# Row maxima of attention: split on GpSimd and moved through DRAM in place of a transposition on TensorE

**Trace summary.** One profiled execution on the slowest core, in us unless ns is written; L12 is line 12 of the kernel. 1 busy time (PEld: TensorE's weight loads), 2 busy tenths in 40 slices (PEclk: granted clock), 3 DMA queues, 4 the chain that ended last, 5 costly groups with the idle time before them and its releaser, 6 DMA issues. The chain is left out here.

```text
span 2177.3 us, 37712 instructions
## 1 busy us (share of the span) xinstructions
PE 2067.2 (95%) x10928; PEld 973.4 (45%) x10928; DVE 1656.5 (76%) x2591; ACT 1305.3 (60%) x2516; POOL 196.6 (9%) x414
## 2 busy tenths in 40 slices
PE   7999999999999999799999889999999999999897
PEld 4543333333333333588888443333333333333254
DVE  5358888888888885478778568888888888789153
ACT  2307777777777777433332217777777777677554
POOL 2100000000000000132232100000000000000055
PEclk9959999999999999999999978999999999999557
DMA  8611111121112110000000241111112111110001
GB/s 282 221 31 30 31 37 30 41 40 31 36 30 50 30 30 1 1 1 0 0 0 1 102 114 31 37 31 37 30 30 51 30 38 30 30 37 16 1 20 58
DMA packets 59402, 91.32 MB, mean 42 GB/s; under 512 B 13353, under 2 KB 28338, under 8 KB 59314
## 3 DMA queue, kind: packets, MB, share of 16 engines
q1 hardware_dynamic: 58354, 89.50, 17.0%
q10 hardware_dynamic: 960, 0.85, 0.1%
HBM read 59.37 MB, written 29.88 MB: 41 GB/s over the span
## 5 line engine op out<-in xcount | busy, mean ns | idle before, releaser
L830 DVE TENSOR_REDUCE minus_max<-psum 128x1 f32<-128x1024 f32 x1024 | 1207.0, 1219 | 183.7 <-PE psum L691 183.5
L803 ACT ACTIVATE scratch<-psum 128x512 f32<-128x512 f32 x2048 | 1067.8, 604 | 417.8 <-PE psum L737 406.5
L737 PE MATMUL psum<-q_stack,k_stack 50*128 50x512 f32 x2048 | 807.0, 475 | 21.8 <-ACT scratch L803 21.2
L691 PE MATMUL psum<-k_stack,q_stack 48*128 48x512 f32 x2048 | 694.3, 451 | 39.5 <-DVE minus_max L830 22.8
L720 PE MATMUL psum<-scratch,v_group 128*32 128x512 f32 x4096 | 566.2, 626 | 4.2
L691 PEld LDWEIGHTS psum<-k_stack,q_stack 48*128 48x128 f32 x2048 | 323.9, 194 | 521.3 <-DVE minus_max L830 416.8
L737 PEld LDWEIGHTS psum<-q_stack,k_stack 50*128 50x128 f32 x2048 | 342.3, 189 | 218.0 <-ACT scratch L803 200.5
L992 PE MATMUL psum<-expert_w_sb,scratch 128*128 128x256 f32 x1024 | 236.2, 382 | 0.1
L992 PEld LDWEIGHTS psum<-expert_w_sb,scratch 128*128 128x128 f32 x1024 | 189.8, 190 | 29.1 <-DVE scratch L1223 3.3
L671 POOL COPY v_group<-v_res 128x512 f32 (+1 forms) x32 | 19.5, 614 | 1403.1 <-PE psum L720 1350.2
L720 PEld LDWEIGHTS psum<-scratch,v_group 128*32 128x32 f32 x4096 | 83.4, 109 | 140.0 <-ACT scratch L803 71.0
(11 more groups left out here) (119 smaller groups left out, 1266.6 us busy)
## 6 DMA issues: line engine op xcount, KB each, us to landing
q_stack<-q_parts SPq DMA_DIRECT2D x384, 64.0 KB, 2.2
k_stack<-k_parts SPq DMA_DIRECT2D x192, 128.0 KB, 4.2
q_parts<-scratch SPq DMA_DIRECT2D x16, 1024.0 KB, 4.2
k_parts<-scratch SPq DMA_DIRECT2D x8, 1024.0 KB, 4.4
x_res<-in_x SPq DMA_DIRECT2D x8, 512.0 KB, 7.0
q_stack<-max_parts SPq DMA_DIRECT2D x256, 4.0 KB
out<-x_res SPq DMA_DIRECT2D x8, 512.0 KB, 2.9
expert_w_sb<-in_expert_w SPq DMA_DIRECT2D x2, 1024.0 KB
```

The lines of the kernel that those rows point to most:

```text
L691: ins = pe.matmul(m.psum[:, S_BANK + 2 * slot + kh, :], m.q_stack[rows, half_r % 4, pair, t * P:(t + 1) * P], m.k_stack[rows, half_r // 2 ...
L737: pe.matmul(m.psum[:, ST_BANK + i % ST_BANKS, :], m.k_stack[rows, r // 2 % 2, h // 2, s * P:(s + 1) * P], m.q_stack[rows, r % 4, h // 2, : ...
L803: act.activation(probs[s % P_SLOTS][:, h, :], m.psum[:, ST_BANK + i % ST_BANKS, :], ACT.Exp, scale=SCALE).then_inc(exp_done, 1)
L830: dve.tensor_reduce(minus_max[:, par, unit:unit + 1], banks, AX.XY, ALU.max, negate=True).then_inc(item_done, 1)
```

**Old kernel.**

| what | value |
|---|---|
| time, median of 3 runs | 2158.34 us (2154.88 to 2159.54) |
| the profiled execution: its time | 2179.29 us |
| the profiled execution: its span | 2177.3 us |
| TensorE, mean granted clock | 0.934 |
| PE, PEld busy | 2067.2 us (95%), 973.4 us (45%) |
| DVE busy | 1656.5 us (76%) |
| ACT busy | 1305.3 us (60%) |
| POOL busy | 196.6 us (9%) |
| DMA | 59402 packets, 91.32 MB; queue q1 17.0% of 16 engines |

**Task.**

```python
def _L0_attn_ref(x, mask, Wq, Wk, Wv, Wout):
    n, s, d = x.shape                       # 4, 1024, 256; 16 heads of 16
    scale = 1.0 / np.sqrt(DH).astype(np.float32)
    q = (x @ Wq).reshape(n, s, H, DH)
    k = (x @ Wk).reshape(n, s, H, DH)
    v = (x @ Wv).reshape(n, s, H, DH)
    attn = jnp.einsum('nqhd,nkhd->nqkh', q, k) * scale
    attn = jax.nn.softmax(attn, axis=-2)
    z = jnp.einsum('nqkh,nkhd->nqhd', attn, v).reshape(n, s, d)
    z = jnp.einsum('nqd,de->nqe', z, Wout)
    return x + z
...
x = x + _layernorm(_L0_attn_ref(_layernorm(x), ...))
x = x + _layernorm(_L0_ffn_ref(_layernorm(x), ...))     # mixture of 8 experts
x = x + _layernorm(_L1_attn_ref(_layernorm(x), ...))    # the same with one k and v for all heads
x = x + _layernorm(_L1_ffn_ref(_layernorm(x), ...))     # a DFT filter
```

**Change tried.** VectorE's split and TensorE's transposition of the maxima are taken out, and with them an item of the ring (18 become 17 in a half). GpSimd takes minus_max as it stands, queries on partitions, and splits it in two operations, for one pair of heads at a time: the first pair when the half begins, the second when its maxima are there, in the middle. SyncE's queue stores each pair's parts in DRAM (runs of 16 B) and loads them again, words 16 B apart, into two rows of the stack for each side. The next half's first transposed score matmul waits for all four loads.

```diff
@@ attention
-    MAX_LOADS = 16 * 2 * PARTS
+    MAX_LOADS = 16 * 2 * HPS
-        max_parts = ctx.enter_context(nc.sbuf_tensor(f"max_parts_{layer}", [UNITS, 2, PARTS, P], F32R))
+        max_parts = ctx.enter_context(nc.sbuf_tensor(f"max_parts_{layer}", [P, 2, HPS, QT, PARTS, 2], F32R))
@@ items of a half
-                if s == 5 and 0 <= n + 1 < HALVES:
-                    out.append((s, "max", None))
@@ sync
-                    sp.wait_ge(item_done, start_of(J, r) + max_item(r) + 1)
-                    for side in range(2):
-                        for s in range(PARTS):
-                            row = side * ROW_TILE + ROWS + s
-                            dst = m.q_stack[row:row + 1, (r + 1) % 4, :, :].bitcast(F32)
-                            sp.dma_start(dst.rearrange("o h (t q) -> o (h t) q", q=P),
-                                         max_parts[side * SIDE:(side + 1) * SIDE, nxt, s, :].bitcast(F32)
-                                         ).then_inc(max_loaded[nxt], 16)
-
+                    for pair in range(HPS):
+                        sp.wait_ge(max_split, HPS * (n + 1) + pair + 1)
+                        sp.dma_start(max_dram[nxt, pair, :, :, :].rearrange("(t q) s i -> q t (s i)", q=P),
+                                     max_parts[:, nxt, pair, :, :, :].bitcast(F32).rearrange("q t s i -> q t (s i)")
+                                     ).then_inc(max_stored[pair], 16)
+                        sp.wait_ge(max_stored[pair], 16 * (n + 2))
+                        for side in range(2):
+                            row = side * ROW_TILE + ROWS
+                            dst = m.q_stack[row:row + PARTS, (r + 1) % 4, pair, :].bitcast(F32)
+                            sp.dma_start(dst,
+                                         max_dram[nxt, pair, :, :, side].rearrange("q s -> s q"),
+                                         allow_slow_non_contiguous=True).then_inc(max_loaded[nxt], 16)
@@ gpsimd
-            with pool.Fori(1, GROUPS // 2) as J:
-                v_copy(J, 0)
-                v_copy(J, 1)
+            def period(J, r):
+                n = PER * J + r
+                static = isinstance(J, int)
+                if r % 2 == 0 and (not static or (n >= 2 and n // 2 + 1 < GROUPS)):
+                    pool.wait_ge(pv_done, n * KT)
+                    v_copy(J, r // 2 + 1)
+                if not static or 0 <= n + 1 < HALVES:
+                    par = (r + 1) % 2
+                    ge(pool, max_loaded[par], MAX_LOADS * (2 * J + (r + 1) // 2))
+                    for pair in range(HPS):
+                        count = HPS * (n + 1) + pair + 1
+                        pool.wait_ge(item_done, start_of(J, r) + pair * maxima_of_next(r))
+
+                        def of_pair(ap):
+                            return ap.rearrange("p (i h t) -> p i h t", i=2, h=HPS)[:, :, pair, :]
+
+                        high, low = (max_parts[:, par, pair, :, i, :].rearrange("p t i -> p i t") for i in range(PARTS))
+                        new = of_pair(minus_max[:, par, :])
+                        pool.tensor_tensor(high, new, m.zeros[:, 0:SIDE].rearrange("p (i t) -> p i t", i=2), ALU.add).then_inc(max_high, 1)
+                        pool.wait_ge(max_high, count)
+                        pool.tensor_tensor(low, new, high.bitcast(F32), ALU.subtract).then_inc(max_split, 1)
@@ tensor
-                if kind == "max":
-
-                    ins = pe.transpose(banks[0:UNITS, 0, 0:P], minus_max[:, half_r % 2, :], m.ident[:, :])
@@ vector, a unit
+                        if s == KT // 2 and unit < SIDE and not (isinstance(J, int) and n < 0):
+
+                            dve.wait_ge(max_split, HPS * (n + 1))
                         dve.tensor_reduce(minus_max[:, par, unit:unit + 1], banks, AX.XY, ALU.max,
                                           negate=True).then_inc(item_done, 1)
-                    elif kind == "max":
-                        par = (r + 1) % 2
-                        n = PER * J + r
-
-                        ge(dve, max_loaded[par], MAX_LOADS * (2 * J + (r + 1) // 2))
-                        row = banks[0:UNITS, 0, 0:P]
-                        chain.then(dve.tensor_copy(max_parts[:, par, 0, :], row))
-                        dve.tensor_tensor(max_parts[:, par, 1, :], row, max_parts[:, par, 0, :].bitcast(F32),
-                                          ALU.subtract).then_inc(item_done, 1)
@@ build
+    max_dram = nc.dram_tensor("max_parts", [2, HPS, HQ, PARTS, 2], F32).ap()
```

More of the change, by code:

```diff
@@ L152, in __init__ @@
         self.ones = sb("ones_row", [1, P])
+        self.zeros = sb("zeros", [P, HG * HQ // P // 2])
         self.psum = ctx.enter_context(nc.psum_tensor("psum", [P, 8, 512], F32))
@@ L195, in _ @@
             dve.memset(m.ones[:, :], 1.0)
+            dve.memset(m.zeros[:, :], 0.0)
             dve.memset(m.k_stack[32:64, :, :, :].bitcast(F32), 1.0)
@@ L513, in projection, with attention @@
     return {"gpsimd": gpsimd, "vector": vector, "run": run}
-def attention(nc, m, layer, stacks, nxt, loads=None):
+def attention(nc, m, layer, stacks, nxt, max_dram, loads=None):
     shared = layer == 1
@@ L538, in attention @@
         dve_steps = sem("dve_steps_att")
+        max_high, max_split = sem("max_high"), sem("max_split")
+        max_stored = [sem(f"max_stored{i}") for i in range(2)]
         probs = [m.scratch[:, i * HG * HQ:(i + 1) * HG * HQ].rearrange("p (h q) -> p h q", h=HG)
@@ L622, in ring, with out_at, maxima_of_next @@
             return [(s, kind, unit, base + i, (starts[r] + i) % 2) for i, (s, kind, unit) in enumerate(shape)]
-        def out_item(r):
+        def out_at(r):
             return [i for i, it in enumerate(items(r)) if it[1] == "out"][0]
-        def max_item(r):
-            return [i for i, it in enumerate(items(r)) if it[1] == "max"][0]
+        def maxima_of_next(r):
+            return len([it for it in items(r) if it[0] < KT // 2])
         block = ctx.enter_context(nc.Block())
@@ L661, in _, with v_copy @@
         def _(pool):
-            def v_copy(J, r):
-                ge(pool, pv_done, (2 * J + r - 1) * 2 * KT)
+            def v_copy(J, g):
                 if shared:
-                    b = (2 * J + r) // (GROUPS // B)
+                    b = (2 * J + g) // (GROUPS // B)
                     src = m.v[:, bass.ds(b * (GROUPS // B), 1), :, 0:DH].rearrange("p o t (h d) -> p (o t) h d", h=1)
@@ L669, in v_copy @@
                 else:
-                    src = m.v[:, bass.ds(2 * J + r, 1), :, :].rearrange("p o t (h d) -> p (o t) h d", h=HG)
-                pool.tensor_copy(m.v_group[:, r % 2, :, :, 0:DH], src).then_inc(v_ready, 1)
+                    src = m.v[:, bass.ds(2 * J + g, 1), :, :].rearrange("p o t (h d) -> p (o t) h d", h=HG)
+                pool.tensor_copy(m.v_group[:, g % 2, :, :, 0:DH], src).then_inc(v_ready, 1)
+            def period(J, r):
[17 more added lines that the diff above has]
+                        pool.tensor_tensor(low, new, high.bitcast(F32), ALU.subtract).then_inc(max_split, 1)
             v_copy(0, 0)
             v_copy(0, 1)
-            with pool.Fori(1, GROUPS // 2) as J:
-                v_copy(J, 0)
-                v_copy(J, 1)
+            loop(pool, period)
             nxt["gpsimd"](pool, "early")
@@ L696, in unit_half, with out_item @@
                     ins.then_inc(item_full, 1)
-            def item(J, r, kind, index, slot, half_r, last_unit_in_front=False):
-                ge(pe, item_done, index if kind == "max" and last_unit_in_front else index - 1)
-                banks = m.psum[:, S_BANK + 2 * slot:S_BANK + 2 * slot + 2, :]
-                if kind == "max":
-                    ins = pe.transpose(banks[0:UNITS, 0, 0:P], minus_max[:, half_r % 2, :], m.ident[:, :])
[L705 to L709, removed]
+            def out_item(J, r, index, slot, half_r):
+                ge(pe, item_done, index - 1)
+                pe.wait_ge(zt_ready, PER * J + r)
+                for t in range(QT):
+                    ins = pe.transpose(m.psum[:, S_BANK + 2 * slot, t * P:(t + 1) * P],
+                                       zt[half_r % 2][:, t * P:(t + 1) * P], m.ident[:, :])
                 ins.then_inc(item_full, 1)
@@ L761, in period @@
                     for _, kind, unit, index, slot in here:
-                        if kind == "max":
-                            front = todo[[x[1] for x in todo].index("max") - 1]
-                            item(J, r, kind, index, slot, r + 1, front[0] < KT // 2)
                         if kind == "out":
-                            item(J, r, kind, index, slot, r - 1)
+                            out_item(J, r, index, slot, r - 1)
                     if not shared and r == HALVES - 1 and s == 4:
@@ L785, in take_out @@
                 if not (isinstance(J, int) and n - 3 < 0):
-                    act.wait_ge(item_done, start_of(J, r) - 2 * FULL + out_item(LOOP_FROM) + 1
```

(11 more changed lines are left out.)

**Estimate beforehand.** The prediction took each half to be bound by its first score matmul waiting for all loads: 57 us of words plus 9 us made about 22 us some 67, 2,880 us more over 64 halves; forecast 5,000 us, 8 in 10 between 3,200 and 7,000.

**After the run.** Change in run time: +21.7%.

The changed kernel took 2634.0 us (median of 4 runs, 2615.52 to 2655.07) against 2158.94 us (4 runs, 2154.88 to 2163.03): 1.217 times as long (95% interval 1.208 to 1.226), 475 us more, or 7.4 us in each of the 64 halves. Some executions of a kernel are a per cent or more longer at a lower granted clock, so ratios with an interval are of the fast runs alone, medians are of all, and the profiled executions of both kernels here (2179.29 and 2655.07 us) are slow ones. The forecast had the direction and a loss six times too large.

A forecast was written before the change was run, and what follows sets the result against it.

The forecast's parts named there:

- What TensorE is spared: TensorE's step with the maxima's transposition: taking the item out saves 0.65 us in each of 64 halves, 42 us in all.
- Two engines for each two-row load: Maxima's loads from DRAM: each runs on two engines, 512 packets on each; a half's four put 2048 on the same two.
- the other side: Maxima's loads spread over 16 engines, landing some 9 us after mid-half, hidden: 2,117 us; faster by over 0.2% given 0.2.
- 28 ns a word: Single-word packets of the maxima's loads: 28 ns each on their engine, so 2048 take 57 us.
- 2,048 words in a row on the path: Next half's first score matmul waits for all four loads: 57 us of words plus 9 us, a half some 67 us.
- The landing behind the last word: Path from split to load: two passes through a store and a load, some 2.2 us landing each, 9 us more.

**Why the prediction was right in its direction and wrong in its size.**

**The main cause.** Each pair of heads moves 2,048 single words of 4 B through the DMA engines, and that takes 9 to 12 us from issue to landing. For the second pair it starts only in mid-half, when TensorE has 10.4 us of work left. In a half read from the trace the maxima came 15.3 us after mid-half (0.5 us split, 2.65 us store, 12.1 us loads). TensorE waited 5.2 us in an average half, and its next steps ran in part at half the clock, some 3 us more. With the same stores, loads and waits, but with the loads reading rows of 2 KB, so that no transfer moves single words, the kernel took 2118.6 us in place of 2634.0. "The Trainium skill" has it as a rule, page "DMA: Bandwidth & Descriptors", section "Rules for kernel authors": a strided last dimension becomes one descriptor for each element. The trace agrees, with 4,096 more packets a half for 4,096 words.

**What TensorE is spared (right).** The prediction took 0.65 us a half, 42 us in all, for the step that lost its item. With all transfers left out the kernel took 2112.8 us against 2160.9: 48 us, 28 to 73 by the interval.

**Two engines for each two-row load (right, with less weight than it was given).** The packets of the changed kernel count to 40 end packets a half, as two loads a pair on two engines and one store on 16 make. But splitting each load into one-row loads on 16 engines took the landing only from 12.1 to 9.0 us, and the time to 2418 us. That was also the way in which the prediction saw the time end on the other side: words spread over 16 engines would take 3.6 us a pair, be there some 9 us after mid-half and hide, at 2117 us. They do not: their packets are over in 3 us, but they land some 5 us later, 12.7 us after mid-half.

**28 ns a word (this step failed).** The prediction priced a word on its engine at 28 ns, and this is the larger of its two errors. The changed kernel moved the words of a pair, 1,024 on each of two engines, in some 8 us: 8 ns a word and engine, a third to a quarter of the estimate. The 28 ns were read from the share of 16 engines that 64 packets of the kernel before took, half of them of 512 B and half end packets. Read in the same way, the words took 13 ns each (20.1% of 16 engines for 8 us, 1,982 packets), while the two engines finished one every 8 ns. Such packet times overlap, so their sum is not the time that passes.

**2,048 words in a row on the path (this step failed too).** The prediction made the half as long as all its words on an engine and two round trips, 67 us in place of 22. But the first pair's maxima exist when the half begins, and their words run beneath its steps (772 to 780 us, in a half from 763.24 to 793.52). Only the second pair is on the path, and of its 15.3 us TensorE's remaining work hides 10.4. A half grew by 7.4 us and not by 45. As an estimate from these numbers, 28 ns with the second pair alone would still have made a half 23 us longer (28.7 + 0.5 + 4.4 - 10.4), and 8 ns with all words in a row only 3 us (16.4 + 9 - 22).

**The landing behind the last word (too small in the prediction).** The prediction allowed 2.2 us from issue to landing for each store and load, besides the words' own time. After the last packet alone there passed some 2.5 us for the words loaded on two engines, 5 us for those loaded on 16, and 9 us for words in the store.

**The clock (not in the prediction).** A wait of 4 to 5 us took the granted clock from 1.00 to 0.50. Behind one such wait two steps took 4.06 and 4.07 us in place of 2.61, and the third 2.96. Over the whole execution TensorE was busy for 2241.7 us, against 2019.1 us for the same number of matmuls in the kernel whose loads read rows of 2 KB: 223 us of the 535 between them, beside 312 us of idle time. A shorter wait did not give this back. With one-row loads on 16 engines TensorE waited 117.3 us in all in place of 331.8, and was busy for the same 2241.9 us. Eighteen idle matmuls in the wait did not hold the clock (2648 us), so no run shows what the kernel would take with the wait and without the fall.

**Words cost about the same on either side.** With the words in the store, on 16 engines, and whole rows in the loads, the kernel took 2622.8 us: the store landed in 11.3 us, the loads in 1.9. Part of that time is another delay, up to 4 us, since the second pair's store waited on the queue for the first pair's. Issuing the stacks' loads at another place showed that their meeting with the words costs nothing that shows: the words landed in 11.5 us on average with it and without. That run took 2901 us because the key stack then came too late.

What stays open is what passes between the last word's packet and the landing. All that the runs give is the whole: 2,048 words landed in 9 to 12 us, 4 to 6 ns a word, whether their packets took 8 us, 3 or less.

**What to carry to other kernels.**

Count the contiguous runs of a small transfer and not its bytes: 8 KB in 2,048 words took 9 to 12 us to land on either side of the copy, and 2 to 3 us in runs of 16 B or 2 KB. Spreading the words over 16 engines in place of 2 took off 3 us and no more. A layout change through DRAM needs its words somewhere, so compare it with the transposition that it replaces, here 0.65 us. When a new transfer is late, set its landing against the work left from the point where its data exist, and add the steps at the lower clock behind the wait: waits of 1.8 us a half cost as much of it here as waits of 5.2. A queue works in order, so a slow store in front also holds back the one behind it, here by up to 4 us.

**What was unexpected of the hardware.**

- The end of the packets is not the landing. Words stored to DRAM: packets over at about 720 us, landed at 729.04. Words loaded over 16 engines: over by 776, landed at 780.98. Rows of 2 KB landed 1.9 us after their issue, all included.
- Small runs are not all alike: a store of 512 runs of 16 B landed in 2.65 us, one of the same 8 KB in 2,048 words in 11.3 us.
- A filled wait did not keep TensorE's clock: it fell from 1.00 to 0.56 at 759 us, after 4.39 us of matmuls in one row half, 0.40 us of waiting and 0.7 us of the kernel's own matmuls.
- TensorE's busy time rose from 2019.1 to about 2242 us both with waits of 5.2 us a half and with waits of 1.8 us.
